# Attention outputs and softmax sums in column tiles of TensorE, sums inverted by 32x32 transposes

**Trace summary.** How to read it: one execution, slowest core, us unless ns; L and a number is a source line. 1 busy time by engine, 2 the same in 40 slices (tenths; PEclk the granted TensorE clock), 3 DMA queues, 4 the chain that set the end, 5 groups by cost and what they waited for, 6 DMA issues and landing times.

```text
span 1300.4 us, 16148 instructions; the slowest of 8 cores (1279.3 to 1300.4 us)
## 1 busy us (share of the span) xinstructions
PE 1142.9 (88%) x5478; PEld 452.5 (35%) x5478; DVE 892.9 (69%) x1765; ACT 615.4 (47%) x679; POOL 255.1 (20%) x344
## 2 busy tenths in 40 slices
PE   2887998985579785799999999999899999999997
PEld 0222333321123231233333333333344444444443
DVE  4767879977589875646464637444679778877774
ACT  3787999995445485745555555555011111111110
POOL 2143454444313111111121212111200000000000
PEclk9899999997789998899999999999999999999999
DMA  9999967669689669534241606030523333232303
GB/s 243 305 306 315 295 201 199 188 191 310 199 254 311 166 193 245 172 41 146 33 147 23 164 13 166 13 78 13 158 89 82 89 82 86 85 89 58 90 33 81
DMA packets 135618, 193.54 MB, mean 149 GB/s; under 512 B 94193, under 2 KB 94961, under 8 KB 135538
## 3 DMA queue, kind: packets, MB, share of 16 engines
q1 hardware_dynamic: 120050, 149.52, 41.4%
q0 software_dynamic: 15488, 42.98, 11.9%
HBM read 138.42 MB, written 33.69 MB: 132 GB/s over the span
## 4 chain that ended last, share of the span: by engine, by line
PE 60%; DMA 14%; DVE 14%; ACT 6%; issue 3%; POOL 2%; SPq 1%; POOLq 0%; DVEq 0%; ACTq 0%
PE ps L790 28%; PE ps L885 16%; PE ps L566 9%; DMA stage<-wu 6%; PE ps L548 5%; ACT P L554 5%; DMA stage<-wd 2%; DVE asum L411 2%; DMA RB<-rd_s 2%; DMA stage<-wg 1%; ACT G L424 1%; DVE U L572 1%; DVE G L428 1%; DMA AT<-at_s 1%; DVE T L798 1%
## 5 line engine op out<-in xcount | busy, mean ns | idle before, releaser
L554 ACT ACTIVATE P<-ps 128x1024 bf16<-128x1024 f32 x512 | 491.6, 1021 | 228.3 <-PE ps L548 226.4
L566 PE MATMUL ps<-P,V 128*128 128x512 bf16 x1024 | 275.5, 391 | 17.3 <-DVE U L572 16.7
L796 ACT ACTIVATE T<-ps,tsc 128x512 f32<-128x512 f32 x128 | 87.9, 687 | 390.9 <-PE ps L790 332.1
L790 PE MATMUL ps<-wuq,xqT 128*128 128x512 fp8e4 x1024 | 249.4, 384 | 23.0 <-DVE h L802 16.0
L790 PE MATMUL ps<-wgq,xqT 128*128 128x512 fp8e4 x1024 | 248.1, 383 | 16.0 <-DVE T L798 10.2
L885 PE MATMUL ps<-wdq,hqT 128*128 128x512 fp8e4 x1024 | 229.2, 380 | 0.0
L548 PE MATMUL ps<-Q,K 64*128 64x512 bf16 x1024 | 180.1, 394 | 27.1 <-ACT P L554 23.8
L790 PEld LDWEIGHTS ps<-wuq,xqT 128*128 128x128 bf16 x1024 | 99.8, 99 | 149.8 <-issue 34.7
L790 PEld LDWEIGHTS ps<-wgq,xqT 128*128 128x128 bf16 x1024 | 99.1, 98 | 140.2 <-issue 27.9
L885 PEld LDWEIGHTS ps<-wdq,hqT 128*128 128x128 bf16 x1024 | 100.5, 98 | 121.4 <-issue 1.6
L566 PEld LDWEIGHTS ps<-P,V 128*128 128x128 bf16 x1024 | 80.7, 99 | 172.1 <-issue 115.5
(11 more groups left out here) (93 smaller groups left out, 765.5 us busy)
## 6 DMA issues: line engine op xcount, KB each, us to landing
stage<-wu SPq DMA_DIRECT2D x64, 512.0 KB, 13.6
stage<-wd SPq DMA_DIRECT2D x58, 512.0 KB, 8.0
stage<-wg SPq DMA_DIRECT2D x42, 512.0 KB, 20.0
stage<-xT SPq DMA_DIRECT2D x16, 512.0 KB, 12.6
RB<-rd_s POOLq DMA_DIRECT2D x64, 128.0 KB, 6.1
XB<-x SPq DMA_DIRECT2D x16, 512.0 KB, 6.4
xp_s<-XB SPq DMA_DIRECT2D x16, 512.0 KB, 2.6
Y<-xp_s SPq DMA_DIRECT2D x16, 512.0 KB, 4.0
```

The source lines that it names most:

```text
L554: exp_tok[i] = act.do(lambda e: e.activation(P_sb[i % 4][:, :], bank(sb, 2), AF.Exp, bias=-C0, scale=0.125), pv_tok.get(i - 4), t)
L566: t = pe.do(lambda e, h=h: e.matmul(bank(4 + h), V_sb[buf][:, kc, 64 * h:64 * h + 128], P_sb[i % 4][:, 512 * h:512 * h + 512], start=(kc = ...
L790: tp = pe.do(lambda e, ic=ic, w=w, bk=bk: e.matmul(bank(bk), xqT[b][:, ic, :], W_sb[w][:, 8 * q + ic, sl], start=(ic == 0), stop=(ic == 7) ...
L796: ta = act.do(lambda e: e.activation(T[:, :], bank(gb), AF.Tanh, bias=0.0, scale=tsc[:, t:t + 1]), tp, T_free[k], sc_tok[t])
```

**Old kernel.**

| what | value |
|---|---|
| time, median of 3 | 1291.2 us |
| profiled execution, slowest core: time / span | 1301.89 us / 1300.4 us |
| TensorE matmul busy | 1142.9 us (88%) |
| VectorE / ScalarE / GpSimd busy | 892.9 / 615.4 / 255.1 us |
| granted TensorE clock, mean of the core | 0.962 |
| TensorE busy in 100 to 200, 200 to 300, 300 to 400 us | 87.9, 80.0, 69.8 of 100 us |
| TensorE busy in 400 to 500, 500 to 600 us | 82.1, 81.6 of 100 us |
| TensorE busy in 800 to 900 us, 900 to 1000 us | 98.8, 92.5 of 100 us |
| ScalarE busy in 100 to 200 us, 300 to 400 us | 88.6, 51.2 of 100 us |

**Computes.**

```python
q, k, v = (qkv[0] * scale, qkv[1], qkv[2])
attn = softmax(einsum('bhnd,bhmd->bhnm', q, k), axis=-1)
out = einsum('bhnm,bhmd->bhnd', attn, v)
x = layernorm(x + grouped_linear(out, w_proj, b_proj))
h = silu(bitlinear(x, w_gate)) * bitlinear(x, w_up)
x = layernorm(x + bitlinear(h, w_down))
```

**Patch.** The stationary operands shrink to 64 columns. Per step there are now four matmuls in place of two behind the scores: two with ones (the sums of head 0 in PSUM rows 0 to 63 and of head 1 in rows 64 to 127 of bank 5) and two with V (the outputs, likewise, in bank 4), each with a column tile position. V loses its columns of ones in SBUF and DRAM. `norm` transposes the bank of sums in 32x32 blocks on VectorE, inverts 128x16 numbers, and transposes them back with a broadcast; one GpSimd multiplication over 128 partitions follows, 3 steps later, or at once for the last pair of heads. The last pair's rows (AO7) stay in SBUF, and the projection reads them there, while AT is loaded for the other seven. Tile 0 is loaded at step 226 and projected at steps 242 and 244. The weight credits change from 0.75 to 0.95 after step 230 and from 0.75 to 0.8 in the later part; the matmul that totals a weight sum goes into a feed-forward bank once those tiles run.

```diff
@@ -113,9 +113,8 @@
     y_d = nc.dram_tensor("y", [2048, 1024], F32, kind="ExternalOutput")
     k_s = nc.dram_tensor("k_s", [8, 128, 2048], BF16, kind="Internal")
-    v_s = nc.dram_tensor("v_s", [8, 128, 3072], BF16, kind="Internal")
+    v_s = nc.dram_tensor("v_s", [8, 128, 2048], BF16, kind="Internal")
     q_s = nc.dram_tensor("q_s", [8, 128, 1024], BF16, kind="Internal")
-    rd_s = nc.dram_tensor("rd_s", [32, 1024], F32, kind="Internal")
     at_s = nc.dram_tensor("at_s", [16, 128, 8, 128], BF16, kind="Internal")
     xp_s = nc.dram_tensor("xp_s", [2048, 1024], F32, kind="Internal")
...
@@ -139,10 +138,11 @@
         W_o.append(wo)
     xT_sb, _ = alloc("xT_sb", [128, 8, 2048], BF16, at=wo)
     K_sb = [alloc(f"K{i}", [128, 2048], BF16)[0] for i in range(2)]
-    V_sb = [alloc(f"V{i}", [128, 16, 192], BF16)[0] for i in range(2)]
+    V_sb = [alloc(f"V{i}", [128, 16, 128], BF16)[0] for i in range(2)]
     Q_sb = [alloc(f"Q{i}", [128, 1024], BF16)[0] for i in range(2)]
     P_sb = [alloc(f"P{i}", [128, 1024], BF16)[0] for i in range(4)]
-    AO = alloc("AO", [128, 512], BF16)[0]
+    AO = [alloc(f"AO{i}", [128, 512], BF16)[0] for i in range(2)]
+    AO7 = alloc("AO7", [128, 1024], BF16)[0]
     AT = alloc("AT", [128, 8, 128], BF16)[0]
     blo, _ = alloc("blo", [128, 1024], BF16, at=off[0] - 2048)
     b3, _ = alloc("b3", [128, 1024], BF16)
...
@@ -186,10 +186,10 @@
         t_, o_ = alloc(f"Y2{i}", [128, 1024], F32)
         Y2.append(t_)
         Y2_o.append(o_)
-    U_sb = [alloc(f"U{i}", [128, 1024], F32)[0] for i in range(2)]
-    U_sb += [alloc(f"U{2 + i}", [128, 1024], F32, at=XB_o[i])[0] for i in range(2)]
-    RB = alloc("RB", [128, 512], F32)[0]
-    R8 = [alloc(f"R8{i}", [128, 16], F32)[0] for i in range(2)]
+    U_sb = [alloc(f"U{i}", [128, 512], F32)[0] for i in range(2)]
+    RB = [alloc(f"RB{i}", [128, 512], F32)[0] for i in range(2)]
+    DT = alloc("DT", [128, 512], F32)[0]
+    RC = alloc("RC", [128, 16], F32)[0]
     ones, _ = alloc("ones", [128, 128], F32)
     asum, _ = alloc("asum", [128, 96], F32)
     wst, _ = alloc("wst", [128, 24], F32)
...
@@ -363,9 +360,7 @@
             wst[:, 8 * w:8 * w + 1], asum[:, 32 * w:32 * w + 32], AX.X, ALU.add), dve.sem.tok())
         box = {}
-        def total():
-            b = 6 + unit[0] % 2
-            unit[0] += 1
+        def total(b):
             t_red[w] = pe.do(lambda e: e.matmul(
                 ps[:, 512 * b:512 * b + 1], ones[:, :], wst[:, 8 * w:8 * w + 1],
                 start=True, stop=True), t_red[w], t_ones, *free[b])
...
@@ -374,7 +369,18 @@
             free[b] = [t]
             t_stat[w] = dve.do(lambda e: e.reciprocal(wst[:, 8 * w + 2:8 * w + 3],
                                                       wst[:, 8 * w + 1:8 * w + 2]), t)
-        later.append((now[0] + 4, total))
+        def due():
+            if gu_on[0]:
+                totals.append(total)
+                return
+            b = 6 + unit[0] % 2
+            unit[0] += 1
+            total(b)
+        later.append((now[0] + 4, due))
+    totals = []
+    gu_on = [False]
     def final_w(w):
         if w not in t_stat:
...
@@ -472,14 +478,12 @@
                     ps[:, 512 * b + 128 * i:512 * b + 128 * (i + 1)],
                     xT_sb[:, g, 512 * j + 128 * i:512 * j + 128 * (i + 1)], wt,
                     start=True, stop=True), *pre, tick=(i == 3))
-            dst = V_sb[buf][:, 4 * j:4 * j + 4, :].rearrange(
-                "p k (a c) -> p k a c", a=3)[:, :, 0:3:2, :]
-            src = bank(b).rearrange("p (k a c) -> p k a c", k=4, a=2)
-            t = dve.do(lambda e: e.tensor_copy(dst, src), tp, last_pv.get(p - 2), vst.get(p - 2))
+            dst = V_sb[buf][:, 4 * j:4 * j + 4, :].rearrange("p k c -> p (k c)")
+            t = dve.do(lambda e: e.tensor_copy(dst, bank(b)), tp, last_pv.get(p - 2), vst.get(p - 2))
             vt[(p, j)] = t
             if j == 3:
                 vst[p] = pool.dma(sem(f"vst{p}"), v_s[p],
-                                  V_sb[buf][:, :, :].rearrange("p k c -> p (k c)"), t, t_v1[buf])
+                                  V_sb[buf][:, :, :].rearrange("p k c -> p (k c)"), t)
         else:
             tp = pe.do(lambda e: e.matmul(bank(b), wt, xT_sb[:, g, 512 * j:512 * j + 512],
                                           start=True, stop=True), *pre)
...
@@ -557,65 +562,67 @@
         free[sb] = free[sb + 1] = [exp_tok[i]]
     def emit_pv(i):
         P, qc, kc = step_of(i)
         buf = P % 2
+        first = kc == 0
+        last = kc == 15
         for h in range(2):
-            pre = [exp_tok[i], vt[(P, kc // 4)], t_v1[buf]]
-            if kc == 0:
-                pre.append(pv_free[h])
             t = pe.do(lambda e, h=h: e.matmul(
-                bank(4 + h), V_sb[buf][:, kc, 64 * h:64 * h + 128], P_sb[i % 4][:, 512 * h:512 * h + 512],
-                start=(kc == 0), stop=(kc == 15)), *pre, tick=(h == 1 or kc == 15))
-            if kc == 15:
-                u = 2 * P + qc
-                ub = u % 4 if u < 14 else u % 2
-                td = dve.do(lambda e, h=h: e.tensor_copy(U_sb[ub][:, 512 * h:512 * h + 512], bank(4 + h)),
-                            t, *u_free[ub])
-                pv_free[h] = td
-                free[4 + h] = [td]
+                ps[64 * h:64 * h + 64, 2560:3072], onesb[:, 64 * h:64 * h + 64],
+                P_sb[i % 4][:, 512 * h:512 * h + 512], start=first, stop=last,
+                tile_position=(0, 64 * h)), exp_tok[i], t_onesb, den_done[0] if first else None,
+                tick=(last and h == 1))
+        td = t
+        for h in range(2):
+            t = pe.do(lambda e, h=h: e.matmul(
+                ps[64 * h:64 * h + 64, 2048:2560], V_sb[buf][:, kc, 64 * h:64 * h + 64],
+                P_sb[i % 4][:, 512 * h:512 * h + 512], start=first, stop=last,
+                tile_position=(0, 64 * h)), vt[(P, kc // 4)], u_done[0] if first else None,
+                tick=(h == 1))
         pv_tok[i] = t
         last_pv[P] = t
-        if kc == 15:
-            norm(2 * P + qc, td)
-    def norm(u, td):
+        if last:
+            norm(2 * P + qc, td, t)
+    def norm(u, td, tu):
         P, qc = divmod(u, 2)
+        p, qg = P % 8, 2 * (P // 8) + qc
         b = u % 2
-        p, qg = P % 8, 2 * (P // 8) + qc
-        ub = u % 4 if u < 14 else u % 2
-        U = U_sb[ub]
-        lags = (13, 8, 8) if u < 14 else (8, 5, 5) if u < 17 else (3, 2, 2)
-        s = sem(f"den{b}")
-        pool.dma(s, R8[b][0:64, 0:8], U[64:65, 0:512].rearrange("r (q c) -> r q c", c=8),
-                 td, r8_tok[b])
-        t1 = pool.dma(s, R8[b][64:128, 0:8], U[0:1, 512:1024].rearrange("r (q c) -> r q c", c=8))
-        def recip():
-            t2 = dve.do(lambda e: e.reciprocal(R8[b][:, 8:16], R8[b][:, 0:8]), t1, r8_tok[b])
-            t3 = pool.dma(sem(f"rds{b}"), rd_s[u].rearrange("(q c) -> q c", c=8), R8[b][:, 8:16], t2)
-            r8_tok[b] = t3
-            def bcast():
-                sr = sem("rb")
-                pool.dma(sr, RB[0:64, :], rd_s[u:u + 1, 0:512].broadcast_to([64, 512]), t3, rb_free[0])
-                t4 = pool.dma(sr, RB[64:128, :], rd_s[u:u + 1, 512:1024].broadcast_to([64, 512]))
-                def mult():
-                    ta = pool.do(lambda e: e.tensor_tensor(
-                        AO[0:64, :], U[0:64, 0:512], RB[0:64, :], ALU.mult), ao_free[0],
-                        pool.sem.tok(), t4)
-                    tb = pool.do(lambda e: e.tensor_tensor(
-                        AO[64:128, :], U[64:128, 512:1024], RB[64:128, :], ALU.mult))
-                    rb_free[0] = tb
-                    u_free[ub] = [tb, t1]
-                    t5 = pool.dma(sem(f"at{P}_{qc}"),
-                                  at_s[4 * qg:4 * qg + 4, :, p, :].rearrange("t r q -> r t q"),
-                                  AO[:, :].rearrange("r (t q) -> r t q", t=4), tb, ta)
-                    ao_free[0] = t5
-                    at_tok[(p, qg)] = t5
-                later.append((now[0] + lags[2], mult))
-            later.append((now[0] + lags[1], bcast))
-        later.append((now[0] + lags[0], recip))
+        den_done[0] = dve.do(lambda e: e.transpose(DT[:, :], bank(5)), td)
+        u_done[0] = dve.do(lambda e: e.tensor_copy(U_sb[b][:, :], bank(4)), tu, u_free[b])
+        free[5] = [den_done[0]]
+        free[4] = [u_done[0]]
+        t2 = dve.do(lambda e: e.reciprocal(
+            RC[:, :], DT[:, :].rearrange("r (k c) -> r k c", c=32)[:, :, 0]), den_done[0])
+        t3 = dve.do(lambda e: e.transpose(
+            RB[b][:, :].rearrange("r (k c) -> r k c", c=32),
+            RC[:, :].rearrange("r (k c) -> r k c", c=1).broadcast_to([128, 16, 32])), t2, u_free[b])
+        def mult():
+            if p == 7:
+                ao7_tok[qc] = u_free[b] = pool.do(lambda e: e.tensor_tensor(
+                    AO7[:, 512 * qc:512 * qc + 512], U_sb[b][:, :], RB[b][:, :], ALU.mult),
+                    pool.sem.tok(), t3, u_done_of[u], ao7_free[qc])
```

(74 more changed lines are left out.)

**Outcome.** The kernel needs nearly the same time, 0.35% less.

The changed kernel takes 1287.12 us (median of 10, 1286.11 to 1290.59) where the kernel before takes 1292.06 us in the same session: ratio 0.9965, 95% interval 0.995 to 0.998. In a later session it took 1289.37 us against 1291.63 us: 0.9986, interval 0.9968 to 1.0003, which just includes no change. So the gain is 2 to 5 us, where 13 us were forecast, and 1287 us lies in the range given. The ratios leave out executions in which one die ran at a lower clock.

What follows compares the result with a forecast made beforehand. It took TensorE's idle time and instruction stream length as what counts: 28 us removed (stalls and about 8 us together) less 15 us added for tiling changes and the rest, net 13 us, so 1278 us, range 1261 to 1307.

Steps and rivals of the forecast that it cites:

- the earlier tile 0: Before the feed-forward tiles: starting tile 0 sooner leaves fewer attention-only steps, a gain within an estimated 8 us.
- the stalls in front of the projections: TensorE idle 13.39, 6.46 and 4.96 us before projections; first and third should vanish, second shrink by some 2 us.
- tile 1: Second TensorE stall in front of projections, 6.46 us, forecast to shrink by some 2 us.
- tile 8: Third TensorE stall in front of projections, 4.96 us, forecast to vanish.
- about 8 us together: Estimated gain: lower clock after first stall (about 3 us), fewer attention-only steps, VectorE not behind a late sum's DMA.
- the column tiles' streaming time: Attention sums and outputs: eight column-tiled matmuls per two-step period replace four full ones, streaming time unchanged if pairs overlap.
- their price: One more tiling change per two-step period, 0.1 us; 26 us over 256 periods, 13 on the path plus 2 of the rest.
- VectorE's addition: Normalisation: two 685 ns evictions become transpose, eviction, second transpose; some 0.6 us more, 32 times, mostly hidden.
- The lower clock: TensorE matmuls run at a lower clock after the first stall; removing that is worth about 3 us.

**Why the prediction was right in direction and wrong in size.**

**Main cause of the outcome.** The change put TensorE 41.9 us ahead at the first down-projection matmul (499.2 against 541.1 us), but the ternary weights that this stage needs were finished only 8.5 us sooner (last conversion 523.4 against 531.9 us). TensorE therefore stood still for 16 to 19 us at about 510 to 528 us behind ScalarE's conversions and the loads they wait for. With 26 of the 32 loads and sums of the third weight matrix left out of both kernels, the same change was worth 15.6 us (1268.51 against 1284.06 us) instead of 2 to 5, and the changed kernel's stall was gone.

**The balance closes.** Up to the first down-projection matmul the trace of the kernel before has 692 score matmuls and that of the changed kernel 660 (4 per period of two attention steps): 8 periods were moved behind that point, at 1.52 us each (from the scores at 897.00 us to the down projection at 898.52 us in the changed kernel) 12 us, an estimate. The 83 later periods that both have cost 0.11 us more each, 9 us. The kernel before takes 352.0 us from there to the last scores, and 352.0 + 12 + 9 = 373 us. The changed kernel took 395.8 us, and 373.0 us once those loads and sums were left out: the wait for the weights, with its slow restart, is 22.8 us. So 12 us were work put off, 9 the price of column tiles, and 23 were lost to the wait: 44 us, the whole lead of 41.9 and 2 more.

**The failed step: the earlier tile 0 was counted as a gain, and the weights had no term.** The prediction added up the stalls in front of the projections (13.39 us of tile 0, 2 us of tile 1, 4.96 us of tile 8) and, within "about 8 us together", what an earlier tile 0 saves because fewer attention-only steps stand before the feed-forward tiles. The stalls were rightly read. With tile 0 put late again (and the weight credit after step 230 back at 0.75), the waits of 13.39 and 6.46 us in front of the projections are gone (the longest left is 3.3 us), and the feed-forward tiles start at 342.9 instead of 365.2 us with the same 564 score matmuls done. The earlier tile 0 has the opposite sign. That kernel took 1282.52 us, 0.9872 of the kernel before (0.9843 to 0.9901), where the changed one is at 0.9965 and 0.9986: the early start, with its credit, costs 12 to 15 us by the ratios (from different sessions) and 8.9 us in the profiles.

The reason is that in the stretch up to 530 us TensorE is not the only engine that has to finish: VectorE, ScalarE and the loads must also have the weights ready. An early tile 0 takes attention-only steps away from them, 12 periods' worth (516 score matmuls before the tiles instead of 564). The profile of before showed the danger: 82 of 100 us of TensorE busy between 400 and 600 us, and four pieces of the chain of waits, 20.5 us in all, that are loads of the third weight matrix and end 13 us before the first down-projection matmul (553.31 us on this core, the slowest):

```profile
506.61 5.62 DMA stage<-wd
516.82 6.41 DMA stage<-wd
527.71 5.04 DMA stage<-wd
536.85 3.44 DMA stage<-wd
```

In the kernel before, the last weight conversion starts 9 us before that matmul; in the changed kernel it starts 24 us after it, and that is about the 23 us lost; with tile 0 late it starts 15 us before it. In that kernel the down projection begins at 523.1 us, with the same 692 score matmuls done as before: 18 us sooner at equal work, 8.9 us are then paid for the column tiles, and 3.3 us come back after the attention, 12.4 us in all in the profiles (16.6 us by the medians, 12.8 to 20.4 by the interval). So the change without its early tile 0 gives about the 13 us that were forecast.

**Right: the column tiles' streaming time.** The prediction took it that two column tiles run side by side, as the two row tiles of the scores do. They do: a pair takes a slot of 0.21 to 0.24 us, as one full matmul does. The Trainium skill, in "TensorE: Matmul & The Clock Gate", section "Measured speedup vs the span model", gives a speedup of 2.38 times for three column tiles of 32 columns with 512 moving columns; this trace has about 2 times for two tiles of 64, which agrees in kind.

**Right: their price.** Forecast were 0.1 us per period and 15 us on the path. A period of two attention steps took 4.21 us with column tiles and 4.10 us with full matmuls in their place (a kernel that leaves out part of the computation), and that replacement made the kernel 1277.13 us, 16 to 19 us faster by the ratios and 14 us in the profile. About 0.1 of the 0.11 us stands between the last pair of column tiles and the first full matmul (0.32 us, where full matmuls in their place have 0.21). The Trainium skill, in "TensorEngine Tiling (Array Packing)", section "Key Properties", says that a change of tiling mode drains TensorE, without a figure; the added time at that place agrees with it.

**Right: tile 8.** The stall of 4.96 us after the last attention step is gone, and from the last scores to the last down-projection matmul the kernel takes 380.9 instead of 386.3 us, 5.4 us less (3.3 to 5.4 us less in the other kernels that have the change). This gain reaches the end, as no wait of TensorE behind it is longer than 2.9 us.

**Wrong in detail.** The stall in front of tile 1 was to shrink by 2 us and grew from 6.46 to 9.01 us; it goes away when tile 0 is late. VectorE's addition is 0.8 us per unit (32 units in all), not 0.6. The lower clock was priced after one stall only, and it follows the others too. All are small beside the wait for the weights.

**Not a matter of turns alone.** Giving the weight preparation a larger share of the order beside the feed-forward tiles (credit 1.1 instead of 0.8 per turn) removed the 18 us wait and made the kernel slower, 1297.84 against 1289.37 us: the down projection began 26.8 us later, and TensorE's waits for evictions on VectorE had grown (from 8.6 to 18.5 us and from 5.1 to 14.4 us at the two largest). What was won at the wait was lost in front of it. Which single resource binds the stretch from 325 to 525 us (VectorE's order, the loads, ScalarE) was not taken apart and stays open.

**What to carry to other kernels.**

Time gained on the busiest engine is worth its length only as far as no other stream of work has to be finished at the next join; before counting it, find that join and see when each stream reaches it. When a change moves work across such a join, compare kernels by the work done at a landmark (here the matmuls before the first down projection), not by the landmark's time: a lead of 41.9 us was eaten up by 12 us of work put off, 9 us of dearer periods and 23 us of waiting. A new tiling between two others costs a change each time it occurs, so batch it over more steps.

**What the runs showed of the hardware.**

Two column tiles of 128x64 take the slot of one full matmul: a pair starts every 0.21 to 0.24 us. Their weight loads of 64 columns last 110 to 112 ns each (L571, L578), against 99 ns for 128 columns in the kernel before (L566): half the columns did not make a load shorter. This cost nothing here, since the loads are hidden behind the matmuls.

A VectorE 32x32 block transpose of 128x512 fp32 costs 711 to 712 ns, as much reading PSUM as when its input is 128x16 numbers broadcast in SBUF; a plain copy of the same size out of PSUM costs 652 ns.

After a standstill the matmuls ran at half speed for a few us. The granted clock was 0.50 to 0.52, the lower level of 1.2 GHz, over the next 3.5 to 4 us after stalls of 4.96, 6.46 and 13.39 us in the kernel before and of 9.01 and 18.10 us in the changed one; the pairs of sums and outputs from 529.94 us on take 0.43 us each, where they take 0.22 at 703 us. So a stall costs more than its own length.
